# Cross keys from a context loaded with features as rows, their inverse norms applied as a row

### Which function is being tuned?

```python
x = layernorm(x + self_attention(x))                     # 32 heads of 16, causal
fn = context * rsqrt(mean(context**2, -1) + 1e-6) * fn_w  # features_n
Q = rmsnorm(x @ Wq_w.T + Wq_b) * qn_w
K = rmsnorm(fn @ Wk_w.T + Wk_b) * kn_w                    # the cross keys
x = layernorm(x + softmax(Q @ K.T / sqrt(512)) @ fn)
x = layernorm(x + quantized_swiglu_ffn(x.astype(bfloat16)))  # int8-valued gate, up and down weights
```

### What does the change do?

The context is passed a second time, with features as rows, and loaded before the cross-key weights; the load by positions stays for the attended sum and now comes after them. ScalarE and VectorE split this second copy, times fn_w, straight from its tile. The 32 turning matmuls go. The cross keys are summed without the norms: four matmuls of a matrix of ones with the diagonals spread the inverse norms over all partitions, VectorE copies that row out of PSUM and multiplies it into each chunk of summed keys (`xk_raw`), and ScalarE reads the product. The high-by-low terms change their order, the square sums move behind the softmax of the fourth group, and the programs of TensorE, ScalarE and VectorE are put in a new order. The second copy lies in the tile that held the self-attention key weights, so its loads wait for the self-attention keys; the gate and up weights now lie in the tile of the cross-key weights, and their load waits for the last low part of those.

```diff
@@ -74,7 +74,9 @@
-        w["gu"], w["down"] = w["wk"], w["wv"]
+        w["gu"], w["down"] = w["xwk"], w["wv"]
+        ctx_t, fn_hl = w["wk"], w_hl["wk"]
+        xk_raw, rms_row = sb("xk_raw", [2, S]), sb("rms_row", [S])
...
@@ -84,7 +86,7 @@
-        rms_diag = sb("rms_diag", [ST, P])
+        rms_diag, ones = sb("rms_diag", [ST, P]), sb("ones", [P])
...
@@ -100,7 +102,6 @@
-        fn_hl = sb("fn_hl", [2, KC, S], F32R)
...
@@ -147,7 +148,7 @@
-        spare_bank = bank[7]
+        spare_bank, row_bank = bank[7], bank[1]
...
@@ -207,16 +208,19 @@
                 load(f"wq{c}", w["wq"][:, c], a["wq"][c])
             for k in range(KC):
                 load(f"wv{k}", w["wv"][:, k], a["wv"][k])
+            load("bv", bv_rows[:], a["bv"])
+            sp.wait_ge(done["k_summed"], KC)
+            for d in range(KC):
+                load(f"ctx_t{d}", ctx_t[:, d], a["ctx_cols"][d])
+            load("xwk", w["xwk"][:], a["xwk"])
             for s in range(ST):
                 load(f"ctx{s}", fn[:, s], a["ctx_rows"][s])
-            load("bv", bv_rows[:], a["bv"])
-            load("xwk", w["xwk"][:], a["xwk"])
             load("x_bo", x_bo[:], a["x_bo"])
             load("wo", w["wo"][:], a["wo"])
             load("rows", rows[:], a["rows"])
             load("xwq", w["xwq"][:], a["xwq"])
-            sp.wait_ge(done["k_summed"], KC)
-            load("gu", w["gu"], a["w_gate_up"])
+            sp.wait_ge(done["xwk_lo"], KC)
+            load("gu", w["gu"][:], a["w_gate_up"])
             sp.wait_ge(done["v_summed"], KT)
             load("down", w["down"][:, 0:IC], a["w_down"])
             sp.wait_ge(done["y"], 1)
...
@@ -284,36 +288,32 @@
                 part(0, 1, slice(LOW, LOW + P), True, False)
                 part(1, 1, slice(LOW + P, LOW + HIGH), False, True).then_inc(done["mixed"], 1)
-            def turn_context(d):
-                if d == 0:
-                    pe.wait_ge(done["exp"], 4)
-                if d >= 2:
-                    pe.wait_ge(done["fn_lo"], d - 1)
+            def spread_norms():
+                pe.wait_ge(done["ones"], 1)
+                pe.wait_ge(done["exp"], 6)
                 for s in range(ST):
-                    if d == 0:
-                        pe.wait_ge(done["rms_diag"], s + 1)
-                    ins = pe.matmul(x_bank[d % 2][:, s * P:(s + 1) * P], fn[:, s, d * P:(d + 1) * P], rms_diag[:, s], start=True, stop=True)
-                ins.then_inc(done["fn_turned"], 1)
+                    pe.wait_ge(done["rms_diag"], s + 1)
+                    ins = pe.matmul(row_bank[:, s * P:(s + 1) * P], ones[:], rms_diag[:, s], start=True, stop=True)
+                ins.then_inc(done["rms_spread"], 1)
             def cross_keys(f, first, last):
-                steps = [(s, m, k) for s, m in ((0, 0), (1, 0), (0, 1)) for k in range(KC)]
+                steps = [(s, m, k) for s, m in ((0, 0), (0, 1), (1, 0)) for k in range(KC)]
                 if first == 0:
-                    if f == 0:
-                        pe.wait_ge(done["xwk_hi"], KC)
                     if f < 2:
-                        pe.wait_ge(done["fn_lo"], KC - 1 + f)
+                        pe.wait_ge(done["exp"], 4)
                     else:
-                        pe.wait_ge(done["xk"], f - 1)
+                        pe.wait_ge(done["xk_scaled"], f - 1)
                 for i in range(first, last):
                     s, m, k = steps[i]
                     if f == 0 and (s, m) == (0, 0):
+                        pe.wait_ge(done["xwk_hi"], k + 1)
                         pe.wait_ge(done["fn_hi"], k + 1)
+                    if f == 0 and m == 1:
+                        pe.wait_ge(done["fn_lo"], k + 1)
                     if f == 0 and s == 1:
                         pe.wait_ge(done["xwk_lo"], k + 1)
-                    if f == 0 and m == 1:
-                        pe.wait_ge(done["fn_lo"], k + 1)
                     ins = pe.matmul(x_bank[f % 2][:], w_hl["xwk"][:, s, k, f * P:(f + 1) * P], fn_hl[:, m, k],
                                     start=(i == 0), stop=(i == len(steps) - 1))
                 if last == len(steps):
...
@@ -397,33 +397,29 @@
             low_values(0)
             low_values(1)
             scores(2)
-            turn_context(0)
-            turn_context(1)
             mix(0)
             turn_probs(2)
             turn_probs(3)
             scores(3)
             mix(1)
-            turn_context(2)
-            turn_context(3)
             turn_probs(4)
-            cross_keys(0, 0, 6)
             turn_probs(5)
-            cross_keys(0, 6, 12)
+            cross_keys(0, 0, 8)
             mix(2)
             turn_probs(6)
+            cross_keys(0, 8, 12)
+            turn_probs(7)
+            spread_norms()
             cross_keys(1, 0, 4)
-            turn_probs(7)
+            mix(3)
             cross_keys(1, 4, 8)
-            mix(3)
-            cross_keys(1, 8, 12)
             project_out(0)
             project_out(1)
             project_out(2)
             project_out(3)
-            cross_keys(2, 0, 4)
+            cross_keys(1, 8, 12)
             fold_stats(1)
-            cross_keys(2, 4, 12)
+            cross_keys(2, 0, 12)
             cross_keys(3, 0, 4)
             turn_x2(0)
             turn_x2(1)
...
@@ -557,15 +553,15 @@
                 copy(probs_t[:, n % 2], t_bank[n % 2][:, 0:LOW + HIGH]).then_inc(done[("turned_even", "turned_odd")[n % 2]], 1)
             def context_high(d):
-                act.wait_ge(done["fn_turned"], d + 1)
-                copy(fn_hl[:, 0, d], x_bank[d % 2][:], scale=cols[:, FNW + d:FNW + d + 1]).then_inc(done["fn_hi"], 1)
+                act.wait_ge(loaded[f"ctx_t{d}"], 16)
+                copy(fn_hl[:, 0, d], ctx_t[:, d], scale=cols[:, FNW + d:FNW + d + 1]).then_inc(done["fn_hi"], 1)
             def cross_keys(f):
-                act.wait_ge(done["xk_summed"], f + 1)
-                act.activation(xk_sq[:, f], x_bank[f % 2][:], ACT.Square, bias=cols[:, XBK + f:XBK + f + 1])\
+                act.wait_ge(done["xk_scaled"], f + 1)
+                act.activation(xk_sq[:, f], xk_raw[:, f % 2], ACT.Square, bias=cols[:, XBK + f:XBK + f + 1])\
                    .then_inc(done["xk_sq"], 1)
-                copy(xk[:, f], x_bank[f % 2][:], scale=qkw[:, f:f + 1], bias=xbk_w[:, f:f + 1]).then_inc(done["xk"], 1)
+                copy(xk[:, f], xk_raw[:, f % 2], scale=qkw[:, f:f + 1], bias=xbk_w[:, f:f + 1]).then_inc(done["xk"], 1)
             def root_of_var(n, eps=eps_ln):
                 act.wait_ge(done["var"], n)
...
@@ -591,34 +587,33 @@
             exps(1)
             exps(2)
             exps(3)
-            act.wait_ge(done["ctx_ss"], ST)
-            rsqrt(ctx_rms[:], ctx_log[:], ctx_ss[:], 1.0 / D, eps_rms).then_inc(done["rms"], 1)
+            context_high(0)
+            context_high(1)
             turn(0)
+            context_high(2)
+            context_high(3)
             turn(1)
-            exps(4)
-            context_high(0)
-            exps(5)
-            context_high(1)
             act.wait_ge(loaded["xwk"], 16)
             high("xwk", 0)
             high("xwk", 1)
+            exps(4)
+            exps(5)
             turn(2)
             turn(3)
             high("xwk", 2)
+            exps(6)
             high("xwk", 3)
-            exps(6)
             exps(7)
-            context_high(2)
-            context_high(3)
             turn(4)
             turn(5)
+            act.wait_ge(done["ctx_ss"], ST)
+            rsqrt(ctx_rms[:], ctx_log[:], ctx_ss[:], 1.0 / D, eps_rms).then_inc(done["rms"], 1)
             turn(6)
             turn(7)
             act.wait_ge(done["qkw"], 1)
             cross_keys(0)
+            root_of_var(1)
             cross_keys(1)
-            root_of_var(1)
             cross_keys(2)
             act.wait_ge(done["x2_turned"], 2)
             copy(x2_t[:, 1].rearrange("p h t -> p (h t)"), x2t_bank[1][:, 0:P]).then_inc(done["x2_t_act"], 1)
...
@@ -694,8 +689,22 @@
             def context_low(d):
                 dve.wait_ge(done["fn_hi"], d + 1)
-                dve.scalar_tensor_tensor(fn_hl[:, 1, d], x_bank[d % 2][:], cols[:, FNW + d:FNW + d + 1], f32(fn_hl[:, 0, d]),
+                dve.scalar_tensor_tensor(fn_hl[:, 1, d], ctx_t[:, d], cols[:, FNW + d:FNW + d + 1], f32(fn_hl[:, 0, d]),
                                          ALU.mult, ALU.subtract).then_inc(done["fn_lo"], 1)
+            def square_sum(s):
+                dve.wait_ge(loaded[f"ctx{s}"], 16)
+                if s:
+                    dve.wait_ge(done["ctx_ss"], s)
+                dve.tensor_tensor_reduce(junk_dve[:], fn[:, s], fn[:, s], 1.0, 0.0, ALU.mult, ALU.add, ctx_ss[:, s:s + 1])\
+                   .then_inc(done["ctx_ss"], 1)
+            def scale_keys(f):
+                dve.wait_ge(done["xk_summed"], f + 1)
+                if f >= 2:
+                    dve.wait_ge(done["xk"], f - 1)
```

(47 more changed lines are left out.)

### Where does the old version spend its time?

How to read it: one execution, slowest core, us unless ns; L and a number is a source line. 1 busy time by engine, 2 the same in 40 slices (tenths; PEclk the granted TensorE clock), 3 DMA queues, 4 the chain that set the end, 5 groups by cost and what they waited for, 6 DMA issues and landing times.

```text
span 85.2 us, 1606 instructions; the slowest of 8 cores (83.2 to 85.2 us)
## 1 busy us (share of the span) xinstructions
PE 72.9 (86%) x604; PEld 55.8 (65%) x604; DVE 40.6 (48%) x131; ACT 35.3 (41%) x94; POOL 36.7 (43%) x43
## 2 busy tenths in 40 slices
PE   5969599999999947999999999998989887896510
PEld 4747499978878726977876688645746764873210
DVE  0045266579989569361303242020334478575340
ACT  6044623479532899852274127416410202311020
POOL 5800040199403029904990999999970000000000
PEclk9999999999999996599999999999999999999997
DMA  2999999999899999961000000000000000000001
GB/s 36 309 223 240 293 342 285 349 344 302 299 352 326 360 339 315 343 231 61 0 0 8 0 0 0 0 0 8 0 0 0 0 0 0 0 8 0 0 0 62
DMA packets 4279, 11.57 MB, mean 136 GB/s; under 512 B 432, under 2 KB 816, under 8 KB 3760
## 3 DMA queue, kind: packets, MB, share of 16 engines
q1 hardware_dynamic: 4272, 11.47, 42.3%
HBM read 11.34 MB, written 0.13 MB: 135 GB/s over the span
## 4 chain that ended last, share of the span: by engine, by line
PE 51%; DVE 22%; DMA 9%; ACT 8%; issue 7%; SPq 1%; DVEq 0%; ACTq 0%
PE bank L317 14%; DMA first_sb<-first 9%; PE bank L364 4%; PE bank L355 4%; PE bank L296 4%; DVE neg_max_sb L668 3%; DVE junk_dve_sb L739 3%; PE bank L477 2%; PE bank L502 2%; PE bank L459 2%; PE bank L437 2%; PE bank L332 2%; PE bank L279 2%; PE bank L258 2%; ACT probs_sb L549 2%
## 5 line engine op out<-in xcount | busy, mean ns | idle before, releaser
L234 PE MATMUL bank<-zeros_sb 128*128 128x256 bf16 x93 | 13.4, 301 | 0.9 <-DVE zeros_sb L714 0.9
L317 PE MATMUL bank<-fn_hl_sb,xwk_hl_sb 128*128 128x512 f32 x48 | 13.1, 408 | 0.1
L234 PEld LDWEIGHTS bank<-zeros_sb 128*128 128x128 bf16 x93 | 9.8, 112 | 3.2 <-DVE zeros_sb L714 0.9
L317 PEld LDWEIGHTS bank<-fn_hl_sb,xwk_hl_sb 128*128 128x128 f32 x48 | 8.4, 188 | 2.2 <-issue 0.7
L355 PE MATMUL bank<-x_hl_sb,wk_hl_sb 128*128 128x256 f32 x48 | 6.8, 295 | 1.7 <-ACT x_hl_sb L539 1.6
L355 PEld LDWEIGHTS bank<-x_hl_sb,wk_hl_sb 128*128 128x128 f32 x48 | 6.1, 190 | 2.8 <-ACT x_hl_sb L539 2.6
L549 ACT ACTIVATE probs_sb<-bank,neg_max_sb 128x128 f32<-128x128 f32 (+1 forms) x16 | 6.6, 438 | 2.4 <-DVE neg_max_sb L668 2.4
L862 POOL TENSOR_TENSOR wv_hl_sb<-wv_sb,wv_hl_sb 128x512 fp32r<-128x512 f32 x4 | 5.5, 1401 | 3.8 <-ACT wv_hl_sb L539 3.8
L862 POOL TENSOR_TENSOR xwk_hl_sb<-xwk_sb,xwk_hl_sb 128x512 fp32r<-128x512 f32 x4 | 5.0, 1288 | 4.5 <-ACT xwk_hl_sb L539 4.5
L894 POOL TENSOR_TENSOR first_sb<-first_sb,rows_sb 128x512 f32<-128x512 f32 x4 | 5.0, 1286 | 3.1 <-DMA first_sb<-w_gate_up 3.1
L900 POOL TENSOR_SCALAR fn_sb<-fn_sb,ctx_rms_sb 128x512 f32<-128x512 f32 x4 | 6.3, 1566 | 0.0
(11 more groups left out here) (163 smaller groups left out, 134.2 us busy)
## 6 DMA issues: line engine op xcount, KB each, us to landing
rows_sb<-rows SPq DMA_DIRECT2D x1, 1216.0 KB, 18.5
first_sb<-first SPq DMA_DIRECT2D x3, 384.0 KB, 5.2
wq_sb<-wq SPq DMA_DIRECT2D x4, 256.0 KB, 8.7
wv_sb<-wv SPq DMA_DIRECT2D x4, 256.0 KB, 9.6
fn_sb<-ctx_rows SPq DMA_DIRECT2D x4, 256.0 KB, 9.5
xwk_sb<-xwk SPq DMA_DIRECT2D x1, 1024.0 KB, 13.2
wo_sb<-wo SPq DMA_DIRECT2D x1, 1024.0 KB, 15.5
xwq_sb<-xwq SPq DMA_DIRECT2D x1, 1024.0 KB, 21.2
```

The source lines that it names most:

```text
L234: pe.matmul(dst[:, 0:2 * P], zeros[:].to_broadcast([P, P]), zeros[:].to_broadcast([P, 2 * P]), start=True, stop=True)
L317: ins = pe.matmul(x_bank[f % 2][:], w_hl["xwk"][:, s, k, f * P:(f + 1) * P], fn_hl[:, m, k], start=(i == 0), stop=(i == len(steps) - 1))
```

### What were the times without the change?

| what | before |
|---|---|
| median of three runs | 87.0 us (86.56 to 87.69) |
| profiled execution: its own time; span of the slowest core (core 3) | 87.31 us; 85.2 us |
| spans of the 8 cores | 83.2 to 85.2 us |
| busy: TensorE matmul / DVE / ScalarE / GpSimd | 72.9 / 40.6 / 35.3 / 36.7 us |
| turning of the context, 32 matmuls (busy; two stretches) | 5.4 us |
| cross keys, 48 matmuls (busy) | 13.1 us |
| moved by DMA; rate over the span | 11.57 MB; 136 GB/s |
| gate and up weights, issue to landing | 23.7 us |
| GpSimd begins to scale the gate and up weights: core 3 / core 1 | 39.48 / 37.82 us |

### Faster or slower?

The edit cost 5.3% of the run time.

| | before | after |
|---|---|---|
| median of ten runs | 87.1 us (86.56 to 87.69) | 91.69 us (91.3 to 92.56) |
| ratio | 1 | 1.0534, 95% interval 1.0485 to 1.0583 |
| profiled execution: its time, its slowest core's span | 87.31, 85.2 us | 92.31, 90.2 us (core 6) |
| spans of the 8 cores | 83.2 to 85.2 us | 88.4 to 90.2 us |
| mean granted clock of the 8 cores | 0.973 to 0.993 | 0.877 to 0.946 |

The kernel became 5.3% slower, and every core did. The slowest core is another one now (6; before, 3), so the last line compares all eight: kappa begins about 3.4 us later, and the rest of the loss lies behind it. Kappa stands for the matmuls on TensorE that end the sum of the squared keys.

The account below looks back on a forecast made before the run. TensorE was taken to set the end up to 56 us, but its 4 to 5 us gain to meet GpSimd's late addition before kappa. Some tenths remained on other cores, sum about -0.2 us, giving 86.8 us, range 84.9 to 88.8.

Parts of the forecast that it names:

- the gain would meet GpSimd before kappa: Before kappa on TensorE: GpSimd's second addition ends near 56.0 us, so kappa begins again near 56 despite TensorE's earlier arrival.
- The starting point: On GpSimd: another 1.05 MB ahead of the gate and up weights costs 3.1 us, so their scaling starts near 42.6.
- the packing: On GpSimd: start of scaling to end of second addition, 15.6 us with 2.2 of waiting for keys, takes 13.4 us packed.
- 4 to 5 us would be gained ahead of kappa: On TensorE ahead of kappa: projection and cross keys come about 4 to 5 us earlier, 5.35 plus some 1 less 1.5.
- The 3.5 us of waiting that I named for kappa: On TensorE at kappa: it gets there some 3.5 us early and waits for GpSimd's addition.
- The terms that I mis-sized: On TensorE: four added matmuls, about 0.5 us, and perhaps 1 us of waiting for the four late square sums.
- a new idle stretch could lower the clock: Before kappa: idling lets the clock fall, doubling the matmuls behind it, about 88.9 us; slower by over 2% had chance 0.17.
- took everything behind kappa as unchanged: Behind kappa, which begins again near 56 us: everything that follows was forecast to stay unchanged.
- the forecast's own picture: At kappa: TensorE comes early and waits for GpSimd's addition, held by the weights' landing; kappa begins near 56 us.

### Why was the prediction wrong?

I forecast no change, 86.8 us in a range of 84.9 to 88.8; the kernel took 91.69 us against 87.1, 5.3% more. I gave 0.17 to slower by over 2%.

**The main cause** is that kappa, the matmuls that finish the keys' square sums, waits for the second of two additions on GpSimd, and that the change made the first of them late. It put the last four matmuls of key chunk 1, their scaling and their squaring behind the output projection, and in GpSimd's program two weighings of context rows, 5.7 us, stand between the first and the second addition. TensorE, which never waited at this place before, waited 2.5 to 3.0 us there on all eight cores, and on seven of them the score matmuls behind it took 2.6 to 3.5 us instead of 1.95. With GpSimd's order turned, so that neither the additions' release nor the weights' landing stood ahead of kappa, and everything else as changed, the kernel took 87.59 us (ratio 1.0102 instead of 1.0534). With chunk 1 alone put back in its old place, on TensorE, VectorE and ScalarE, it took 88.34 us (1.0154). With the two weighings put ahead of the first addition, where they fill the wait for chunk 1, it took 89.9 us (1.0331): on cores where the weights land late, the landing then holds both additions up.

**That the gain would meet GpSimd before kappa: right, and the moment wrong.** I packed the path from the weights' landing to the end of the second addition into 13.4 us, starting near 42.6 us, and so had kappa at 56. The starting point held: scaling began at 40.9 to 43.3 us over the cores. What failed is the packing. It took the keys' squares to be ready when the scaling ends, at 46 to 48 us. The diff moved chunk 1 behind the projection and behind the layer norm's statistics, and the squares came so late that the first addition began at 49.2 to 51.0 us, 0.9 to 4.1 us after GpSimd was ready for it. In the kernel before it had begun at 44.8 to 46.7. Reading the order of three engines' programs, and not only durations, would have shown it.

**That 4 to 5 us would be gained ahead of kappa, so that TensorE waited there: gained, and lost again on the way.** I reckoned 5.35 us of turning matmuls and about 1 us of waiting as saved, against 0.5 us for the four matmuls that spread the norms and perhaps 1 us of waiting for the norms. (The 3.5 us of waiting that I named for kappa do not follow from this sum, which gives 4.8. And 5.35 us is core 3's figure, with one half at the low clock; on the other seven cores the turning took 4.1 us.) TensorE reached kappa at 54.7 to 56.7 us, where before it had begun it at 54.1 to 56.0: nothing was left of the gain. The terms that I mis-sized are those of the norms. The wait, the first of the two new stalls, measured 1.8 to 2.7 us. The four matmuls leave eight records in the trace, as the 16 turning matmuls of the program had left 32, and take 1.13 us at the high clock and not 0.5. And behind the wait the clock stood at 0.50 from 38 to 44 us on the slowest core, so that they took 2.04 us and the next four key matmuls 2.05 (1.17 at the high clock); the sum had nothing for that. Much of the reason for the wait is that the square sums now fall into the stretch in which GpSimd subtracts the low part of the weights. On the slowest core the head shares took 1.27 us beside it and 0.29 without, the first two square sums 1.77 and 1.53 us instead of 0.69 each; those three lose 2.9 us together, about as much as TensorE then waits. With GpSimd's subtraction cut to 16 columns they had their short lengths. With GpSimd's order turned as well, kappa began at 50.6 to 51.7 us and the kernel took 83.66 us, 3.9 us less than with the order alone turned. That kernel leaves out a part of the product; it shows what the stall costs and is not a version to use.

The Trainium skill (SBUF — State Buffer, Who interferes with whom) says that a VectorE instruction with two inputs in SBUF contends with a GpSimd instruction that reads SBUF, and calls the hold on the ports that the two share an exclusive lock. This case agrees that they contend: a square sum, whose two inputs lie in SBUF, gained 0.84 to 1.08 us of length beside GpSimd's instructions of 1.3 to 1.4 us, and lost it when they were cut to 16 columns. No run here tells a lock from a mere slowing.

**That a new idle stretch could lower the clock: right as the way to slower, with too small a chance.** I named it with 88.9 us, for a stall before kappa; the sum itself took everything behind kappa as unchanged, and that step failed too. The low clock came at both stalls, and not instead of a later kappa but on top of it. With 20 matmuls of zeros in the idle time before kappa, the score matmuls behind it went back from 3.53 (slowest core) to 1.95 us, and the kernel took 91.2 us (ratio 1.0396, 1.0297 to 1.0495, against 1.0485 to 1.0583 without them). That is 0.5 us by the medians and 1.2 by the ratios, not clear of the noise, so how much of the 4.6 us is the clock behind the second wait stays open. That a low clock behind a wait costs time shows in another kernel, the one below with 5.45 us of waiting.

The Trainium skill (TensorE: Matmul & The Clock Gate, What's actually happening) says that the gate lets half the pulses through by default and that activity releases it. The trace agrees: 0.50 granted from 38 to 44 us behind the 2.67 us without a matmul.

**Why removing one stall did not help in full.** The two stalls hide one another. With only the first one mended, by the subtraction cut to 16 columns, the kernel still took 89.89 us (ratio 1.0279), because TensorE came to kappa early and waited 5.45 us there, for an addition that now followed at once on the weights' landing. That is the forecast's own picture, with kappa at 56.13 us on the slowest core, and it is still 2.8% slower than before. Before the change the slowest core began kappa at 56.04 us, as late. But now its score matmuls begin 2.86 us behind kappa instead of 1.77 and take 3.68 us instead of 1.95, 2.8 us in all, and its span is 88.0 us instead of 85.2. So the clock behind the long wait accounts for that loss, and the forecast would have been too low even had kappa begun at 56 us.

What stays open: the 1.0% that are left with GpSimd's order turned are not divided between the first stall, its low clock and VectorE's added operations.

### What carries over to other kernels?

When work is taken off the engine that sets the end, write down for the next thing that it waits for the order of the program that produces it, and for each step there what now releases it; a reordering elsewhere in the same change can move a release by microseconds without adding an instruction. On an engine that works strictly in order, put what others wait for ahead of what is needed late: here the scaling of weights, ended at 46.6 us and first read at 77.6, stood ahead of an addition on the critical path. Look in the old trace for the same instruction beside different neighbours; a square sum of 1.67 us among others of 0.69 was the sign there. And price a new wait of TensorE twice, once for itself and once for the clock that may fall behind it.

### What did the runs show of the hardware?

- VectorE's operations with two inputs in SBUF took 2.2 to 4.4 times as long beside GpSimd's subtractions: 1.27 us instead of 0.29, and 1.77 and 1.53 instead of 0.69. In the same stretch a reduction with one input in SBUF kept its length (0.29 us at 30.26 us and at 43.93, when GpSimd scales the gate and up weights, and at 37.69, when it is idle).
- Idle stretches of the same length cost differently. After waits of 2.90, 3.00 and 2.92 us before kappa on cores 1, 0 and 2 of one execution, the score matmuls took 2.02, 2.62 and 3.48 us. Waits of 0.95 and 1.45 us before kappa, with chunk 1 back in its place, left them at 1.95 us.
- The second copy of the context, 1.05 MB, moved the gate and up weights' landing about as its bytes alone would have it (3.1 us, estimated from 342 GB/s): GpSimd began to scale them at 37.7 to 39.5 us before and at 40.9 to 43.3 us after. That their load now also waits for the last low part of the cross-key weights did not set it: with the subtraction cut to 16 columns that part was ready about 4 us earlier (30.9 to 32.0 us instead of 34.9 to 36.1), and the scaling began at 41.5 to 42.9 us.
